# Another order of the stages in each step of a fused attention layer

### What does this kernel compute?

```python
q = (x @ Wq).reshape(8, n, d)            # n = 2048, d = 256
k = (x @ Wk).reshape(8, n, d)
v = (x @ Wv).reshape(8, n, d)
a = einsum('hnd,hmd->hnm', q, k) * d ** -0.5 + adj + adj
a = where(adj == 0, -1e6, a)
a = where(adj == 0, 0, softmax(a))       # along the keys
out = einsum('hnm,hmd->hnd', a, v).transpose(1, 0, 2).reshape(n, 8 * d)
result = layernorm(x + out @ Wout)
```

### What was edited?

The order of a step was g, t, s, o, where "o" took the transfers of the same step. It becomes g, o, s, t, where "o" takes the transfers of the step before. The cuts (shift by the maximum) and exponentials of step t+1 come ahead of the scores, and its sums ahead of the transfers; the high and low halves of the probabilities of step t come among the groups. At the first step of a pair the outputs of the pair before last stand between the halves of the scores. At a pair's end the loads of x transposed (`xt`) now come before those of the rows of x (`xr`). The last pair's steps after the boundary are not changed.

```diff
 for _h in (2, 4):
-    LOADS += [("xr", _h), ("xr", _h + 1), ("xt", _h + 2), ("xt", _h + 3), ("wout", _h - 1), ("wout", _h)]
+    LOADS += [("xt", _h + 2), ("xt", _h + 3), ("xr", _h), ("xr", _h + 1), ("wout", _h - 1), ("wout", _h)]
...
-    items = prologue()
-    for s in range(GROUPS, STEPS):
+    items = prologue() + sums_of(0)
+    for c, tr in enumerate(transfers(0, 0) + transfers(0, 1)):
+        items += [tr, ("cut", 1, c)]
+    items += [("exp", 1, c) for c in range(4)] + scores_of(GROUPS) + sums_of(1)
+    for s in range(GROUPS + 1, STEPS):
         p, u = divmod(s, GROUPS)
         t = s - GROUPS
-        g, o = groups_of(s), weighings(t)
-        if s > GROUPS and u == 0:
...
-            items += [g[0], ("cut", t, 3), ("exp", t, 2)] + halves(t, 1) + [g[1], ("exp", t, 3)] + halves(t, 2)
-            items += [g[2]] + halves(t, 3) + [g[3]]
-            items += [("out", p - 2, 1, i) for i in range(TILES)]
-        elif s > GROUPS:
-            items += g
-        items += sums_of(t) + ([("arg", p - 1)] if u == 0 and p > 1 else [])
...
+        g, o = groups_of(s), weighings(t - 1)
         if u == 0:
...
+            items += [("q", p, 0), ("q", p, 1), ("shift", p - 1, BOTH), ("cut", t, 0), ("cut", t, 1), ("exp", t, 0), g[0]]
+            items += [("cut", t, 2), ("exp", t, 1), ("cut", t, 3), ("exp", t, 2), g[1], ("exp", t, 3)] + sums_of(t)
+            items += [("arg", p - 1)] + halves(t, 0) + [g[2]] + halves(t, 1, 2) + [g[3]] + halves(t, 3)
+            items += o[:3] + [("ot", p - 2, 0), o[3], ("ot", p - 2, 1)]
         else:
...
+            for c in range(4):
+                items += [g[c]] + halves(t, c)
+            if u == GROUPS - 1:
+                items += [("sumfold", p - 1)]
+            items += o
+            if u == GROUPS - 1:
+                items += [("sums", p - 1), ("denom", p - 1)]
+        if u < GROUPS - 1:
+            items += [("cut", t + 1, c) for c in range(4)] + [("exp", t + 1, c) for c in range(4)]
+        if u == 0:
+            items += scores_of(s)[:2] + [("out", p - 2, 0, i) for i in range(TILES)] + splits(("wout", 2 * p - 3))
+            items += scores_of(s)[2:] + [("out", p - 2, 1, i) for i in range(TILES)]
+        else:
+            items += scores_of(s)
...
+        if u == GROUPS - 1:
+            items += [("fold", p, BOTH)] + (splits(("xt", 2 * p + 2), ("xt", 2 * p + 3)) if p < PAIRS - 1 else [])
+            items += transfers(t, 0) + [("top", p, BOTH)] + transfers(t, 1) + splits(("xr", 2 * p), ("xr", 2 * p + 1))
+        else:
+            items += sums_of(t + 1) + transfers(t, 0) + transfers(t, 1)
...
-            items += halves(t + 1, 0, 1, 2, 3) + o
...
-            items += o[:3] + [("ot", p - 1, 0), ("top", p, BOTH), o[3], ("ot", p - 1, 1)]
```

More of the change, by code:

```diff
@@ L122, in schedule @@
 def schedule():
-    items = prologue()
-    for s in range(GROUPS, STEPS):
+    items = prologue() + sums_of(0)
[3 more added lines that the diff above has]
+    for s in range(GROUPS + 1, STEPS):
         p, u = divmod(s, GROUPS)
         t = s - GROUPS
-        g, o = groups_of(s), weighings(t)
-        if s > GROUPS and u == 0:
-            items += [("q", p, 0), ("q", p, 1), ("denom", p - 2), ("shift", p - 1, BOTH), ("cut", t, 0),
-                      ("out", p - 2, 0, 0), ("cut", t, 1), ("exp", t, 0), ("out", p - 2, 0, 1), ("cut", t, 2),
-                      ("exp", t, 1)] + splits(("wout", 2 * p - 3)) + halves(t, 0)
-            items += [g[0], ("cut", t, 3), ("exp", t, 2)] + halves(t, 1) + [g[1], ("exp", t, 3)] + halves(t, 2)
-            items += [g[2]] + halves(t, 3) + [g[3]]
-            items += [("out", p - 2, 1, i) for i in range(TILES)]
-        elif s > GROUPS:
-            items += g
-        items += sums_of(t) + ([("arg", p - 1)] if u == 0 and p > 1 else [])
-        tail = [("sumfold", p - 1), ("sums", p - 1)] if u == GROUPS - 1 else []
@@ L141, in schedule @@
+        g, o = groups_of(s), weighings(t - 1)
         if u == 0:
-            items += [x for c, tr in enumerate(transfers(t, 0) + transfers(t, 1)) for x in (tr, ("cut", t + 1, c))]
-        else:
[L144 to L149, removed]
-                items += splits(("wout", 2 * p - 2)) + (splits(("wout", 2 * p - 1)) if p == PAIRS - 1 else [])
[L151 to L156, removed]
@@ L158, in schedule @@
-        if u < GROUPS - 1:
-            items += halves(t + 1, 0, 1, 2, 3) + o
[L160 to L167, removed]
-            items += o[:3] + [("ot", p - 1, 0), ("top", p, BOTH), o[3], ("ot", p - 1, 1)]
[L169 to L172, removed]
+            items += [("q", p, 0), ("q", p, 1), ("shift", p - 1, BOTH), ("cut", t, 0), ("cut", t, 1), ("exp", t, 0), g[0]]
@@ new lines, in schedule @@
+        if u < GROUPS - 1:
[5 more added lines that the diff above has]
+            items += scores_of(s)
+        if p == 1:
+            items += splits(("wv", 2 * u), ("wv", 2 * u + 1)) + (splits(("wout", 0)) if u == 2 else [])
@@ L174, in schedule @@
+        if u == GROUPS - 1:
[3 more added lines that the diff above has]
+            items += sums_of(t + 1) + transfers(t, 0) + transfers(t, 1)
+            if u == 0:
+                items += splits(("wout", 2 * p - 2)) + (splits(("wout", 2 * p - 1)) if p == PAIRS - 1 else [])
     last = PAIRS - 1
@@ L175, in schedule @@
     t = last * GROUPS
+    o = weighings(t - 1)
     outs = [[("out", p, h, i) for i in range(TILES) for h in range(PAIR)] for p in range(PAIRS)]
-    items += [("exp", t, 1), ("start", last - 1), ("cut", t, 2), ("hi", t, 0), ("lo", t, 0), ("hi", t, 1), outs[last - 1][0]]
-    items += [("lo", t, 1), ("cut", t, 3), ("exp", t, 2), ("exp", t, 3)] + outs[last - 1][1:] + halves(t, 2, 3)
+    items += o[:2] + [("shift", last, BOTH), ("cut", t, 0), ("cut", t, 1), ("exp", t, 0), o[2], ("ot", last - 1, 0)]
@@ L179, in schedule @@
+    items += [("exp", t, 1), ("cut", t, 2), o[3], ("ot", last - 1, 1), ("start", last - 1), ("cut", t, 3)]
+    items += halves(t, 0, 1) + outs[last - 1][:2] + [("exp", t, 2), ("exp", t, 3)] + outs[last - 1][2:] + halves(t, 2, 3)
     for t in range(last * GROUPS, STEPS):
```

### What did one profiled run look like?

How to read it: one execution, slowest core, us unless ns; L and a number is a source line. 1 busy time by engine, 2 the same in 40 slices (tenths; PEclk the granted TensorE clock), 3 DMA queues, 4 the chain that set the end, 5 groups by cost and what they waited for, 6 DMA issues and landing times.

```text
span 398.9 us, 4899 instructions; the slowest of 8 cores (395.6 to 398.9 us)
## 1 busy us (share of the span) xinstructions
PE 387.7 (97%) x1814; PEld 322.2 (81%) x1814; DVE 268.3 (67%) x395; ACT 178.2 (45%) x324; POOL 199.3 (50%) x135
## 2 busy tenths in 40 slices
PE   7899999999999999999999999999999999999993
PEld 6888887888888888888888888888888888778883
DVE  1487888965856487774767467786585658886536
ACT  3453305846254424743535233771615231675532
POOL 0196323593967720974563920578190941034480
PEclk9999999999999999999999999999999999999998
DMA  7922001211020211010000012120000002000000
GB/s 199 300 74 87 2 1 49 85 28 27 7 73 2 53 53 55 26 29 0 0 2 0 0 32 75 29 53 0 2 0 1 2 1 51 2 0 2 0 0 26
DMA packets 7926, 14.19 MB, mean 36 GB/s; under 512 B 864, under 2 KB 1376, under 8 KB 7904
## 3 DMA queue, kind: packets, MB, share of 16 engines
q1 hardware_dynamic: 7904, 13.90, 12.3%
HBM read 13.63 MB, written 0.26 MB: 35 GB/s over the span
## 4 chain that ended last, share of the span: by engine, by line
PE 93%; DVE 5%; DMA 1%; issue 0%; ACT 0%; SPq 0%; DVEq 0%
PE ring L575 23%; PE ring L576 22%; PE ring L577 22%; PE ot_acc L575 7%; PE ot_acc L576 7%; PE ot_acc L577 7%; DMA scores<-operands 1%; PE ring L741 1%; PE ring L583 1%; DVE y L898 1%; PE ring L587 1%; PE ring L588 1%; DVE running_max L832 1%; DVE scores L825 1%; DVE tt L803 0%; DVE scores L864 0%
## 5 line engine op out<-in xcount | busy, mean ns | idle before, releaser
L468 POOL TENSOR_TENSOR pt<-scores,pt 128x512 fp32r<-128x512 f32 x44 | 70.3, 1632 | 55.5 <-ACT pt L537 55.5
L803 DVE SCALAR_TENSOR_TENSOR tt<-ring,tt 128x512 fp32r<-128x512 f32 x72 | 49.5, 689 | 34.9 <-ACT tt L524 34.8
L803 DVE SCALAR_TENSOR_TENSOR gt<-ring,gt 128x512 fp32r<-128x512 f32 x56 | 38.3, 690 | 50.7 <-ACT gt L524 50.6
L524 ACT ACTIVATE gt<-ring 128x512 fp32r<-128x512 f32 x56 | 33.1, 596 | 84.6 <-PE ring L577 84.5
L524 ACT ACTIVATE tt<-ring 128x512 fp32r<-128x512 f32 x72 | 42.7, 598 | 59.3 <-PE ring L577 59.1
L456 POOL TENSOR_TENSOR running_sum<-running_sum,scores 128x1024 f32<-128x1024 f32 x24 | 57.5, 2398 | 12.0 <-DVE pt L869 10.9
L825 DVE TENSOR_TENSOR scores<-ring,bias 128x512 f32<-128x512 f32 x64 | 43.4, 690 | 15.1 <-PE ring L577 13.1
L575 PE MATMUL ot_acc<-tt,wv_split 128*128 128x512 f32 x128 | 50.3, 393 | 0.6 <-DVE tt L803 0.6
L575 PE MATMUL ring<-pt,xr 128*128 128x512 f32 x128 | 50.0, 391 | 0.3 <-DVE pt L869 0.3
L577 PE MATMUL ot_acc<-tt,wv_split 128*128 128x512 f32 x128 | 49.9, 390 | 0.0
L576 PE MATMUL ring<-pt,xr 128*128 128x512 f32 x128 | 49.9, 389 | 0.0
(11 more groups left out here) (131 smaller groups left out, 636.3 us busy)
## 6 DMA issues: line engine op xcount, KB each, us to landing
raw<-operands SPq DMA_DIRECT2D x28, 256.0 KB, 2.7
scores<-operands SPq DMA_DIRECT2D x15, 256.0 KB, 5.6
bias<-adj SPq DMA_DIRECT2D x8, 256.0 KB, 9.5
y<-x_res SPq DMA_DIRECT2D x1, 256.0 KB, 3.0
out<-y SPq DMA_DIRECT2D x2, 128.0 KB, 1.8
```

Source lines behind the costliest of these rows:

```text
L468: nc.gpsimd.tensor_tensor(pt[:, c, 1, :], scores[:, chunk_slot(s, c), :], pt[:, c, 0, :].bitcast(F32), ALU.subtract).then_inc(pt_ready["po ...
L524: nc.scalar.activation(dst[0], src, ACT.Copy, scale=factor).then_inc(hi_ready, 1)
L803: nc.vector.scalar_tensor_tensor(out=dst[1], in0=src, scalar=factor, in1=dst[0].bitcast(F32), op0=ALU.mult, op1=ALU.subtract).then_inc(ban ...
```

### What were the times without the change?

| | before |
|---|---|
| median of 3 runs | 398.96 us (398.2 to 400.83) |
| profiled execution, its time | 400.73 us |
| profiled execution, its span | 398.9 us |
| TensorE matmul busy | 387.7 us, 97% |
| VectorE busy | 268.3 us, 67% |
| ScalarE busy | 178.2 us, 45% |
| GpSimd busy | 199.3 us, 50% |
| chain that ended last | 93% TensorE, 5% VectorE, 1% DMA |
| mean granted TensorE clock, by core | 0.995 to 0.998 |

### What was expected?

The prediction took TensorE to bound the kernel where the change acts and summed 399.0 - 0.5 (relaxed waits) + 0.5 (late loads) = 399.0 us. It predicted 398.9 us, range 397.4 to 402.0.

### Did it help?

The edit hardly moved the run time (+0.35%).

| | before | after |
|---|---|---|
| median of 22 runs each | 398.80 us | 400.63 us |
| lowest run | 398.2 us | 400.0 us |
| ratio after to before, 95% interval | | 1.0035 (1.0019 to 1.0051) |
| profiled execution, span | 398.9 us | 398.3 us |
| VectorE, GpSimd busy | 268.3, 199.3 us | 262.9, 189.8 us |

What follows compares the result with a forecast made beforehand.

Steps and rivals of the forecast that it cites:

- no step in which the order makes TensorE wait: Within a step: VectorE's about 14.3 us and GpSimd's 11.3 us both fit into TensorE's 21.8 us, so no added wait.
- The loads of x rows behind those of x transposed: At pair ends: later loads may hold ScalarE about 1 us, costing TensorE 0 to 0.7 us at each of three.
- The slow case: Late loads hold ScalarE and the queries' split 2.7 us at two ends: 404.4 us; slower by over 1%, chance 0.14.
- What the new order relaxes: TensorE's waits of weighted products on transfers, 0.6 us, and transfers on probabilities, 0.3 us; 0.5 us taken off the sum.
- That a full TensorE leaves nothing to win: In the middle TensorE has no idle time, so a gain over 1% has no source; chance 0.03.

### Why was the prediction wrong?

**The main cause, and the step that failed.** The prediction compared the work of VectorE in a step, 14.3 us, and of GpSimd, 11.3 us, with TensorE's 21.8 us, and from this found "no step in which the order makes TensorE wait". Totals can't show that. At the end of each of three pairs TensorE transposes the maxima of the last scores, and 3.1 us pass from the scores' end until VectorE has folded them and the transposes can start. The kernel before had three weighted products (the "o" items) there at the first two ends, 4.08 us, and two transfers with the transposes of the sums behind them at the last, 3.16 us; each covers the 3.1 us. The change leaves two transfers, 2.72 us, at all three, and TensorE loses 0.40 us at each, 1.2 us in all.

Three kernels show it, each by the time from the first shift transposes (into `shift_row`, at about 62 us) to the last matmul. With the transposes of the maxima moved one transfer later and nothing else, all three waits were gone and that time fell from 329.65 to 327.46 us (about 0.5 us of it by loads that landed sooner). With them one transfer earlier, the gap over the spacing grew to 1.76 us and that time to 333.20 us. And in the kernel before, with its own order, the same shortening at two ends cost 0.80 us, from 327.78 to 328.58 us.

All of it could have been read before, from the fold's place in the order in the code and from VectorE's timeline of the kernel before. At its second end (core 7) the scores' slot ends at 239.99 us, VectorE adds the bias of the last two banks, 0.69 us each, and then come

```profile
241.01 1.23 DVE L832 TENSOR_TENSOR running_max<-running_max,scores 128x1024 f32<-128x1024 f32 x1
242.27 0.69 DVE L838 TENSOR_TENSOR running_max<-running_max 128x512 f32<-128x512 f32 x1
```

The fold ends 2.97 us behind the scores, with the transposes at 244.07 us, so the kernel before had about 1 us to spare there. The prediction used the mean of 1.67 us for a maximum, for the load on VectorE. For the loads it did follow VectorE to the split that stands right behind the fold, 9.3 us after the scores began and so 3.9 us behind their end, but it never held that chain against the transposes.

**The loads of x rows behind those of x transposed: right in kind, small in size.** The prediction had ScalarE held for about 1 us by these loads, and 0 to 0.7 us of TensorE at each of three ends, 0.5 us in the sum. Queries follow only two of the ends, and they cost 0.78 us there. At the second end ScalarE stood for a load for up to 0.63 us, and the groups start 0.3 to 0.86 us late by core, median 0.66 us. At the first end every load had landed and they start 0.11 us late: ScalarE's copies of the rows, 1.15 us for two, now stand ahead of the queries even when nothing is late, which the prediction did not count. With these copies moved behind the queries and nothing else, both losses went, and the time from the first shift transposes to the last matmul fell by 0.76 us, to 328.89 us. The slow case, the full 2.7 us at two ends, did not come: the longest stand in any of the kernels was 1.11 us.

**What the new order relaxes: right, but it doesn't outweigh the rest.** The prediction took off 0.5 us of two waits in the last pair. The wait for the probabilities' low half (a gap 0.43 us over the spacing) went, that of the weighted products for the transfers (0.6 us idle) stayed, as its steps keep their order. From the last shift transposes to the last matmul the kernel before takes 55.44 us and after 54.94 us, 0.50 us less. And with both edits, the transposes later and the copies behind the queries, the kernel in the new order of stages takes 327.27 us from the first shift transposes to the last matmul, 0.51 us under before: that is what the new order is worth once both losses are out. The prediction gave no reason for 0.5 of the 0.9 us that it named, so it is partly luck that the size fits.

**The sum.** At each of three ends the transposes cost 0.40 us ahead of them and 0.03 us behind them, together 1.29 us; the last pair's weighted products, which wait for the low half of a transfer with only one other transfer between, cost 0.32 us; the queries cost 0.78 us; the order gives back 0.51 us. That makes 1.88 us, beside the 1.87 us that were measured. The first two went with the transposes moved, the third with the copies moved. The prediction had the queries at 0.5 us and the gain at 0.5 us, and nothing for the transposes, which with what hangs on them are 1.6 us; so it forecast no change where the kernel became 0.35% slower.

**That a full TensorE leaves nothing to win: held.** No kernel here came more than 0.51 us under before in that time. But 97% busy stands on the pages of both kernels, and does not tell them apart. The Trainium skill, in "Perfetto Trace Analysis", section "Identifying the Most-Contended Engine", says that matmul busy time is not a good measure of how close a kernel is to roofline, because matmuls are pipelined. The trace agrees in this respect: at each of the new waits 0.40 us were lost and 0.24 us shown as idle.

### What carries over to other kernels?

Where one engine is full, a reordering is judged not by whether the others' work fits into a step, but, for each result that the full engine takes back, by the work queued between giving the operand and asking for the result, against the chain of the other engines between the two. Do this first for what happens once in several steps, such as a maximum over all steps, since the steps between say nothing of it. And when a load is moved behind another, look at what stands behind its consumer in that engine's order: ScalarE's wait for a load became TensorE's wait for something else.

### What did the runs show of the hardware?

- A wait costs more than its idle time. A gap of 0.63 us between the starts of two instructions, where 0.23 us is the spacing, shows as 0.24 us idle, and one of 1.99 us as 1.60 us idle: 0.16 us less than the loss each time, as far as a matmul's record of 0.39 us reaches beyond the next start. The first matmul behind the transposes comes late too, 0.38 us after them where they had waited and 0.35 us where not.
- Loads do not land evenly. Of the same two loads of x rows at the same place, in the changed kernel ScalarE stood 0.63 us on core 4, while on core 0 its two copies took 1.34 us together, 0.2 us more than the 1.15 us without a wait. With the transposes moved later one core stood 1.11 us at an end where the rest did not wait. Such a wait spreads the cores: in the changed kernel their times from the first shift transposes to the last matmul lay 0.55 us apart, and 0.07 us with the copies of x rows behind the queries.
- The start sets much of the spread of the cores. The first large matmul began between 16.28 and 19.84 us on the cores of before, while from the first shift transposes on they agreed within 0.1 us. Differences of 0.2% could be read there, when the timed runs, with intervals of about 0.3% either way, could not tell them.
